# Splitting the first loads of a two-layer gated attention kernel, and a new order of its steps

## The chip, the cores and the metric

The kernel runs on the 8 cores of one Trainium2 chip, each core on its own eighth of the batch, with no exchange between them. The metric is the device time in microseconds of the slowest core. A core has five engines that run in parallel and wait for each other through semaphores: TensorE (PE, matmuls and transposes), VectorE (DVE), ScalarE (ACT), GpSimd (POOL), and SyncE (SP), which here only issues the loads and the stores.

## The reference

Cut to what matters. B is 4 batches of 64 tokens of width 512 for one core, x and ctx are [4, 64, 512].

```
x = x + tanh(g_xattn[0]) * attention0(layernorm(x), ctx)      # 16 heads with 4 mixed channels each, softmax over keys
x = x + tanh(g_ffn[0])   * ffn0(layernorm(x))                 # W plus 8 LoRA adapters
x = x + tanh(g_xattn[1]) * attention1(layernorm(x), ctx)      # see below
x = x + tanh(g_ffn[1])   * ffn1(layernorm(x))                 # W_up plus one of 4 LoRA experts, chosen by argmax

def attention1(q, c):         # per batch, "n" is the width 512, "c" the 64 tokens
    qh = softmax(Wq q, over the 64 of a head) / 8
    kh = softmax(Wk c, over n);  vh = Wv c
    context = kh vh^T  (per head)
    out = Wo (context^T qh) + bo
    return out / norm(out) * g * 8
```

`kh` of attention1 reads only ctx and the matrix Wk of block 1. It is the first real work of the kernel: its matmuls need values near the full precision of f32, so each operand is split into a high part (a rounded copy) and a low part (the rest), and the products of the parts are summed.

## The kernel before, in words

Each core holds its 256 tokens as 2 pairs of 2 batches, and four lists of step names set what an engine does, in order: `TENSOR`, `VECTOR`, `SCALAR` and `GPSIMD`. A fifth, `LOADS`, sets the order in which SP issues the DMAs. Every engine runs through its list and waits at each step for the semaphores of what the step reads, so a step that waits holds back all behind it on that engine. A step is named by a kind and its batch or pair. TensorE writes each step's result into one of 3 wide (2 banks) or 2 narrow (1 bank) PSUM regions; `place_tiles` gives them out in turn, and a step that reuses a region waits until the region's last reader is done.

The names that matter here:

- `ch0` to `ch3` (ScalarE) make the high parts of the context rows of batch 0 to 3, `cl0` to `cl3` (GpSimd) the low parts; both stand one above the other in 128 partitions of `c_split`. `kw` makes the high part of the key matrix on ScalarE (line 864), then its low part on VectorE (line 705).
- `kl<b><u>` are the key logits of batch b, half u: 4 matmuls on TensorE (lines 965 and 966), a maximum on VectorE (568), two exponentials on ScalarE (818). `kt` transposes them on TensorE (926) and copies them out (793 on ScalarE, 573 on VectorE). `kc` multiplies them with the context (983).
- `k` is the key projection of block 0 (941, 32 matmuls); it needs `wk` and `c_t`. `q0` and `q1` are the query projections (`wq`), `v0` and `v1` the value projections (`wv`), `xt0` and `xt1` the transposes of the normalised x before them. `vx` fills a constant tile on GpSimd (452, 455). `mx` and `bi` prepare mixing matrices and gated biases from `part`, `scalars` and `biases`; `th` is a tanh of the scalars.
- `lu` (904, ScalarE) scales the adapter matrix `lb0`; `lf0` and `lf1` use it later. `qw` splits the query matrix of block 1.
- In block 1 `xh0` to `xh3` (801, ScalarE) and `xl0` to `xl3` (423 or 637) split the normalised x of a batch, `ql` are query logits, `qs` their shift, exponential and denominator, `qp` the product on GpSimd (479), `qt` the transposes, `g0` and `g1` context matrices, `y` the outputs, `sq` the squared norms (909 on ScalarE), `rt` transposed scale factors.
- At the end `ut` transposes x for the last layer (926, copied by 793), `z` computes the gate (1195) and `u` and `ux` the last projection (1203 to 1219).

SP issues the loads without waiting, but for a few whose destination is still in use: `la` and `lb0` wait until `k` is computed, so all loads behind them wait too.

Of the kernel before, what the change touches and what calls it, by code (L numbers as in the profile page):

```python
# [23 lines left out]
B, S, D = 32 // CORES, 64, 512  # L24
# [51 lines left out]
CONTINUES = {"qs": "ql", "ux": "u", "mt": "sm"}
IN_FIRST_BANK = ("sq", "z", "zt")
# [113 lines left out]
def build(nc, t):  # L191
    with ExitStack() as ctx:
# [28 lines left out]
        const, part = sb("const", [P, CONST_W]), sb("part", [P, PART_W])  # L221
# [10 lines left out]
        wo_t = sb("wo_t", [P, KC, D])  # L232
# [26 lines left out]
        with ExitStack() as early:  # L259
# [98 lines left out]
        def _(sp):  # L358
            def load(name, dst, src):
                sp.dma_start(dst, src).then_inc(loaded[name], 16)  # L360

            def rows_of(name, pair):
                return t[name][columns(pair), :]

            whole = {"k1": k1, "const": const, "part": part, "c_t": c_t, "wk": wk_t, "wq": wq_t, "wv": wv_t, "wv1": wv1, "wo": wo_t,
                     "q1": q1, "gate": gate_t, "lora_up": lora_up, "la": la, "lb0": lb0_t, "wf": wf_t, "wu": wu_t}
            for name in LOADS:
                if name in ("la", "lb0"):
# [9 lines left out]
                if name in ("c0", "c1"):  # L378
                    load(name, c[:, int(name[1])], rows_of("c", int(name[1])))
# [102 lines left out]
        def _(dve):  # L482
# [215 lines left out]
            for step in VECTOR:  # L698
# [91 lines left out]
        def _(act):  # L790
# [67 lines left out]
            for step in SCALAR:  # L858
# [60 lines left out]
        def _(pe):  # L919
# [375 lines left out]
```

## Time and profile before

| | |
|---|---|
| median of 3 runs | 164.15 us (163.9 to 165.27) |
| the profiled execution's own time | 164.49 us |
| its span, slowest core (core 5) | 162.5 us; the other cores 159.6 to 161.0 us |
| PE busy | 144.9 us (89%) |
| DVE busy | 96.7 us (60%) |
| ACT busy | 79.9 us (49%) |
| POOL busy | 47.5 us (29%) |
| chain that ended last | PE 71%, DVE 12%, ACT 7%, issue 4%, DMA 3% |

The span runs from the first to the last instruction of the core; the profiled execution's time has 2.0 us around it. The chain that ended last is followed back from the last instruction, at each step to what released it, so its shares say what set the end. "issue" is time in which an engine waited for nothing that the profile shows.

```profile
PE   7369699999999999999799987799969997879993
DVE  0167691551007997729976468779886981719132
ACT  3335970076679971392106053328775479450300
PEclk9999999999999999999999999999999999995969
DMA  4999930940000000292000025000000000000001
```

These lines cut the span in 40 slices of 4.06 us; a digit is the busy share in tenths. TensorE is not full in the first five slices, while the DMA engines are.

### The profile page before, as it was taken

How to read it: one execution, taken by the hardware profiler on the slowest of the kernel's cores; microseconds unless marked ns; L12 is line 12 of the kernel's file. 1: busy time of each engine (PE TensorE's matmuls, PEld its weight loads, DVE VectorE, ACT ScalarE, POOL GpSimd, SP SyncE). 2: the span in 40 equal slices, each digit the busy share in tenths (PEclk: the TensorE clock that was granted, in tenths of full speed). 3: DMA queues.
4: the chain of work that ended last, by engine and by line, in shares of the span. 5: the costliest groups of instructions: out<-in, count | busy, mean ns of one | idle time of the engine just before them, and what ended most of it. 6: DMA issues, size and time to landing. Idle time of an engine off the chain costs nothing.

```text
span 162.5 us, 3043 instructions; the slowest of 8 cores (159.6 to 162.5 us)
## 1 busy us (share of the span) xinstructions
PE 144.9 (89%) x1170; PEld 108.5 (67%) x1170; DVE 96.7 (60%) x171; ACT 79.9 (49%) x132; POOL 47.5 (29%) x54
## 2 busy tenths in 40 slices
PE   7369699999999999999799987799969997879993
PEld 5147588388865888886348475456757666769791
DVE  0167691551007997729976468779886981719132
ACT  3335970076679971392106053328775479450300
POOL 8614017200000000000004313048789776031410
PEclk9999999999999999999999999999999999995969
DMA  4999930940000000292000025000000000000001
GB/s 83 227 310 248 281 95 0 328 140 0 2 4 0 0 0 2 52 420 52 0 4 0 4 28 230 0 0 0 6 0 0 4 2 0 4 2 0 32 32 65
DMA packets 4206, 10.80 MB, mean 66 GB/s; under 512 B 1216, under 2 KB 1984, under 8 KB 3424
## 3 DMA queue, kind: packets, MB, share of 16 engines
q1 hardware_dynamic: 4192, 10.61, 21.2%
q8 instruction: 9, 0.15, 0.4%
q14 instruction: 5, 0.04, 0.1%
HBM read 10.08 MB, written 0.52 MB: 65 GB/s over the span
## 4 chain that ended last, share of the span: by engine, by line
PE 71%; DVE 12%; ACT 7%; issue 4%; DMA 3%; SPq 0%; POOL 0%; ACTq 0%; DVEq 0%
PE ps_narrow L933 9%; PE ps_narrow L947 8%; PE ps_wide L926 7%; PE ps_narrow L1088 5%; PE ps_narrow L983 4%; PE ps_wide L941 4%; PE ps_wide L1203 4%; PE ps_wide L1026 3%; DVE attn L622 3%; DMA k<-in_k_dram 3%; PE ps_wide L1070 2%; PE ps_narrow L1002 2%; PE ps_narrow L926 2%; ACT ke L818 2%; PE ps_wide L955 2%
## 5 line engine op out<-in xcount | busy, mean ns | idle before, releaser
L442 POOL TENSOR_TENSOR rstd<-mv,eps 128x1 f32<-128x1 f32 x8 | 1.9, 240 | 84.8 <-issue 70.7
L479 POOL TENSOR_TENSOR q_exp<-q_exp,q_rden 128x1024 f32<-128x1024 f32 x8 | 15.3, 1921 | 10.4 <-DVE q_rden L657 10.3
L847 ACT ACTIVATE probs<-ps_wide 128x1024 f32<-128x1024 f32 x8 | 8.1, 1025 | 17.2 <-PE ps_wide L1033 17.2
L568 DVE TENSOR_REDUCE neg_max_k<-ps_wide 128x2 f32<-128x1024 f32 x8 | 9.8, 1222 | 9.4 <-PE ps_wide L966 9.4
L818 ACT ACTIVATE ke<-ps_wide,neg_max_k 128x512 f32<-128x512 f32 x16 | 10.8, 686 | 5.3 <-DVE neg_max_k L568 5.3
L560 DVE SCALAR_TENSOR_TENSOR kz_lo<-ps_wide,const,kz_hi 64x512 fp32r<-64x512 f32 x8 | 5.7, 747 | 12.7 <-ACT kz_hi L809 12.7
L590 DVE TENSOR_REDUCE neg_max<-ps_wide 128x16 f32<-128x1024 f32 x8 | 9.8, 1219 | 3.3 <-PE ps_wide L1013 3.3
L856 ACT ACTIVATE q_exp<-ps_wide 128x1024 f32<-128x1024 f32 x8 | 8.2, 1026 | 6.7 <-PE ps_wide L1070 6.7
L926 PE MATMUL ps_wide<-const,ke 128*128 128x128 f32 x64 | 8.5, 275 | 2.8 <-ACT ke L818 2.8
L926 PEld LDWEIGHTS ps_wide<-const,ke 128*128 128x128 f32 x64 | 7.1, 140 | 5.6 <-issue 2.7
L654 DVE TENSOR_REDUCE q_den<-q_exp 128x16 f32<-128x1024 f32 x8 | 9.6, 1204 | 1.2 <-ACT q_exp L856 1.2
L965 PE MATMUL ps_wide<-c_split,k_h 128*128 128x512 f32 x16 | 7.9, 497 | 2.5 <-DVE k_l L705 2.5
L648 DVE TENSOR_REDUCE q_max<-ps_wide 128x16 fp32r<-128x1024 f32 x8 | 9.5, 1204 | 1.0 <-PE ps_wide L1062 0.9
L793 ACT ACTIVATE q_t<-ps_wide 128x1024 f32<-128x1024 f32 x8 | 8.2, 1022 | 3.3 <-PE ps_wide L926 2.5
L926 PE MATMUL ps_wide<-const,q_exp 128*128 128x128 f32 x64 | 8.5, 276 | 1.1 <-POOL q_exp L479 1.0
L793 ACT ACTIVATE ke_t<-ps_wide 128x1024 f32<-128x1024 f32 x7 | 7.2, 1031 | 3.3 <-PE ps_wide L926 3.2
L926 PEld LDWEIGHTS ps_wide<-const,q_exp 128*128 128x128 f32 x64 | 6.9, 141 | 2.7 <-issue 1.3
L1061 PE MATMUL ps_wide<-q_h,x_split 128*128 128x512 f32 x16 | 7.1, 445 | 1.5 <-issue 1.5
L1088 PE MATMUL ps_narrow<-q_t,g_t 128*64 128x256 f32 x64 | 7.6, 383 | 0.4 <-ACT q_t L793 0.4
L983 PE MATMUL ps_narrow<-ke_t,c_t 128*64 128x512 f32 x32 | 7.3, 599 | 0.0
L947 PE MATMUL ps_narrow<-wo_t,attn_t 128*128 128x512 f32 x16 | 7.3, 596 | 0.0
L933 PE MATMUL ps_narrow<-xn_t,wq_t 128*128 128x256 f32 x32 | 7.2, 379 | 0.0
(156 smaller groups left out, 348.7 us busy)
## 6 DMA issues: line engine op xcount, KB each, us to landing
wk_t<-in_wk_dram SPq DMA_DIRECT2D x1, 1024.0 KB, 8.8
wv_t<-in_wv_dram SPq DMA_DIRECT2D x1, 1024.0 KB, 14.5
wq_t<-in_wq_dram SPq DMA_DIRECT2D x1, 1024.0 KB, 5.1
wf_t<-in_wf_dram SPq DMA_DIRECT2D x1, 1024.0 KB, 4.8
wo_t<-in_wo_dram SPq DMA_DIRECT2D x1, 1024.0 KB, 7.6
wu_t<-in_wu_dram SPq DMA_DIRECT2D x1, 1024.0 KB, 4.9
biases<-in_biases_dram SPq DMA_DIRECT2D x1, 514.0 KB, 12.2
c<-in_c_dram SPq DMA_DIRECT2D x2, 256.0 KB, 4.3
```

The lines of the kernel that those rows point to most:

```text
L479: signal(nc.gpsimd.tensor_tensor(*queries_and_denominators(buffer), ALU.mult), q_prob_ready[buffer])
L568: nc.vector.tensor_reduce(neg_max_k[:, b, 2 * u:2 * u + 2], region(step)[:], AX.X, ALU.max, negate=True).then_inc(kmax_ready, 1)
L590: own.link(nc.vector.tensor_reduce(neg_max[:, b, u], region(step)[:].rearrange("p a (x k) -> p (a x) k", k=S), AX.X, ALU.max, negate=True))
L648: nc.vector.tensor_reduce(q_max[:, buffer], region(step)[:].rearrange("p n (h d) -> p (n h) d", d=DH), AX.X, ALU.max, negate=True).then_in ...
L654: own.link(nc.vector.tensor_reduce(q_den[:, buffer], by_head(q_exp[buffer][:]), AX.X, ALU.add))
L793: empty(step, nc.scalar.activation(dst, src, ACT.Copy))
L818: exp = nc.scalar.activation(ke[:, u, jj], region(step)[:, jj], ACT.Exp, bias=neg_max_k[:, b, 2 * u + jj:2 * u + jj + 1], accum_out=den_k[ ...
L926: mm = nc.tensor.transpose(tile[:, columns(j)], src(j), ident)
L933: mm = nc.tensor.matmul(tile[:, columns(n, TOK)], w[:, k, columns(2 * int(number(step)) + n)], rhs[:, k, :], start=k == 0, stop=k == KC - 1)
L947: mm = nc.tensor.matmul(tile, lhs[:, k, :], rhs[:, k, :], start=k == 0, stop=k == KC - 1)
L983: mm = nc.tensor.matmul(tile[columns(b, S)], c_t[:, n, columns(2 * pair + b, S)], ke_t[:, b, n, :], start=n == 0, stop=n == KC - 1)
L1088: mm = nc.tensor.matmul(tile[columns(b, S), 0:D // 2], g_t[:, pair, b, j, :], q_t[:, b, j, columns(side, D // 2)], start=j == 0, stop=j == ...
```

## The change

The load of the first 128 context rows (`c0`) becomes two of 64 rows (`c0a`, `c0b`), the load of the key matrix (`k1`) two of 256 columns (`k1a`, `k1b`), and `kw` becomes `kw0` and `kw1`, one for each half of the columns, on ScalarE and on VectorE. `kl<b>0` reads only the first half. All five lists get a new order; the lists are shown whole, with the old ones.

```
 TENSOR
-kl00 kl01 kt00 kl10 kt01 kl11 kt10 kl20 kt11 k kl21 kc0 kt20 kl31 xt0 xt1 kl30 kt21 q1 kt31 q0 kt30 km kc1 qm v1 v0
-sm00 sm01 vm0 mt00 ss00 sm10 vm1 mt01 sm11 mt10 ss01 ss10 w0 mt11 ss11 sm20 lf0 mt20 w1 wt0 sm21 wt1 sm30 lf1 at0 mt21
-o0 ss20 ss21 mt30 ft0 w2 sm31 f0 mt31 ss30 ss31 w3 wt2 wt3 ql00 ql01 at1 qs00 o1 ql10 qs01 qt00 ft1 ql11 qs10 f1 qs11
-vo qt01 g0 g1 qt10 ql20 qt11 ql21 qs20 ql30 qs21 ql31 y00 qs30 qt20 qs31 y01 qt21 qt30 sq0 qt31 rt0 y10 y11 ut0 sq1 z0
+kl00 kl01 kt00 kl10 kt01 kl11 kt10 kl20 kt11 k kl21 xt1 kc0 xt0 kt21 kl31 kl30 kt20 q1 kt31 q0 kt30 km kc1 qm v0 v1
+sm00 sm01 vm1 mt00 sm10 ss00 vm0 mt01 sm11 mt10 ss01 ss10 w0 sm20 mt11 ss11 lf0 mt20 w1 wt0 wt1 sm21 lf1 at0 sm30 mt21
+o0 mt30 ss20 ss21 ft0 sm31 w2 f0 mt31 ss30 ss31 w3 wt2 wt3 ql00 ql01 at1 qs00 o1 qs01 ql10 qt00 ft1 ql11 qs10 f1 qs11
+vo qt01 g1 g0 qt10 ql20 qt11 ql21 qs20 ql30 qs21 ql31 y00 qs30 qs31 qt20 y01 qt21 sq0 qt30 qt31 rt0 y10 y11 ut0 sq1 z0
 rt1 u0 zt0 ux00 ut1 ux01 z1 u1 zt1 ux10 ux11
 VECTOR
-kw kl00 kl01 sx1 kt00 kl10 kl11 mx id kl20 bi sx0 n01 n00 kl21 k kl31 xt0 kl30 km qm sm00 mt00 sm01 sm10 mt01 mt10
-sm11 mt11 sm20 w0 mt20 lf0 wt0 wt1 sm21 lf1 mt21 sm30 o0 n10 mt30 sm31 w2 mt31 f0 n20 xl0 wt2 wt3 ql00 ql01 qs00 o1
-n11 ql10 qs01 ql11 qs10 f1 qs11 n21 g0 xl2 g1 ql20 ql21 qs20 ql30 ql31 qs21 qs30 qs31 yn0 rt0 n30 yn1 z0 rt1 n31 ux00
-z1 ux01 ux10 ux11
+kw0 kw1 kl00 kl01 kt00 kl10 sx1 kl11 kl20 sx0 mx n01 kl21 bi n00 k xt0 id kl31 kl30 km qm sm00 mt00 sm01 sm10 mt01
+mt10 sm11 w0 mt11 sm20 mt20 lf0 wt0 wt1 sm21 lf1 mt21 sm30 o0 n10 mt30 w2 sm31 mt31 f0 n20 xl0 wt2 wt3 ql00 ql01 qs00
+o1 n11 ql10 qs01 ql11 qs10 f1 qs11 n21 g1 xl2 g0 ql20 ql21 qs20 ql30 ql31 qs21 qs30 qs31 yn0 rt0 n30 yn1 z0 rt1 n31
+ux00 ux01 z1 ux10 ux11
 SCALAR
-ch0 kw ch1 kl00 ch2 th kl01 kl10 kt01 kl11 kt10 ch3 kt11 kl20 kc0 kl21 kt20 xt1 kt21 kl31 q1 kl30 kt31 kt30 q0 km kc1
-qm v1 lu v0 ss00 vm0 ss01 qw ss10 vm1 ss11 w1 at0 ss20 ss21 ft0 ss30 ss31 xh0 xh1 w3 at1 qs00 qs01 ft1 qt00 qs10 uw
-qs11 vo qt01 xh3 xh2 qt10 qt11 qs20 qs21 y00 qs30 qs31 qt20 y01 qt21 sq0 qt30 qt31 y10 y11 sq1 ut0 uh0 zt0 ut1 uh1 zt1
+ch0 kw0 ch1 kw1 kl00 kl01 th ch2 kt01 kl10 kl11 kt10 kl20 ch3 kt11 xt1 kl21 lu kc0 kt21 qw kl31 kt20 q1 kt31 kl30 kt30
+q0 km kc1 qm v0 v1 vm1 ss00 vm0 ss01 ss10 ss11 w1 at0 ss20 ss21 ft0 ss30 ss31 xh0 xh1 w3 at1 qs00 qs01 ft1 qs10 qt00
+uw qs11 vo qt01 xh2 qt10 xh3 qt11 qs20 qs21 qs30 qs31 y00 y01 qt20 qt21 sq0 qt30 qt31 y10 y11 ut0 sq1 uh0 zt0 ut1 uh1
+zt1
 GPSIMD
-vx cl0 cl1 i01 cl2 i00 b00 b01 cl3 i10 qw b10 i20 xl1 qp00 b11 ...
+cl0 vx cl1 cl2 i01 cl3 i00 b00 qw b10 i10 i20 xl1 b01 qp00 b11 ...
 LOADS
-c0 scalars k1 const c1 x1 wk c_t gate x0 biases part q1 wv wo1 la wq lora_up lb0 wv1 wf wo wu
+c0a c0b scalars k1a const k1b biases x1 c1 wk c_t part x0 q1 wq lb0 wo gate wv wv1 la lora_up wf wo1 wu

 # VECTOR, step kw
-                    dve.wait_ge(k1_hi_ready, 1)
-                    dve.wait_ge(loaded["k1"], 16)
-                    nc.vector.tensor_tensor(k1_l[:], k1[:], k1_h[:].bitcast(F32), ALU.subtract).then_inc(k1_lo_ready, 1)
+                    some = columns(n[0], D // 2)
+                    dve.wait_ge(k1_hi_ready, n[0] + 1)
+                    dve.wait_ge(loaded["k1a" if n[0] == 0 else "k1b"], 16)
+                    nc.vector.tensor_tensor(k1_l[:, some], k1[:, some], k1_h[:, some].bitcast(F32), ALU.subtract).then_inc(k1_lo_ready, 1)
 # SCALAR, step kw
-                    act.wait_ge(loaded["k1"], 16)
-                    nc.scalar.activation(k1_h[:], k1[:], ACT.Copy).then_inc(k1_hi_ready, 1)
+                    some = columns(n[0], D // 2)
+                    act.wait_ge(loaded["k1a" if n[0] == 0 else "k1b"], 16)
+                    nc.scalar.activation(k1_h[:, some], k1[:, some], ACT.Copy).then_inc(k1_hi_ready, 1)
 # SCALAR, step ch
-                    act.wait_ge(loaded[f"c{n[0] // 2}"], 16)
+                    act.wait_ge(loaded["c1" if n[0] >= 2 else "c0b" if n[0] else "c0a"], 16)
 # TENSOR, key_logits
-                if nth(f"kl{b}{u}") == 0:
-                    pe.wait_ge(k1_hi_ready, 1)
-                    pe.wait_ge(k1_lo_ready, 1)
+                pe.wait_ge(k1_hi_ready, u + 1)
+                pe.wait_ge(k1_lo_ready, u + 1)
```

## Rows read from the trace of the kernel before

**Rows 1.** The spans and mean granted clocks of the cores, the slowest core.
```profile
core 5: 162.5 us, clock 0.979
```
**Rows 2.** The chain of waits, core 5, until `k`: start, duration (us), what.
```profile
1.64 4.23 DMA k<-in_k_dram
...
5.90 0.64 ACT k_h L864
...
6.56 0.70 DVE k_l L705
...
7.40 0.77 PE ps_wide L965
...
8.59 0.43 PE ps_wide L965
...
9.48 1.24 DVE neg_max_k L568
...
10.74 1.46 ACT ke L818 x4
...
12.33 1.08 PE ps_wide L926 x8
...
13.44 1.22 DVE ke_t L573
```
**Rows 3.** The timeline of ScalarE, core 5: start, duration (us), instruction, idle before.
```profile
12.60 0.20 ACT L875 ACTIVATE tanh_g<-scalars 128x4 f32<-128x4 f32 x1
...
19.40 1.05 ACT L793 ACTIVATE ke_t<-ps_wide 128x1024 f32<-128x1024 f32 x1
```
**Rows 4.** The chain of waits, core 5, the step `k`.
```profile
20.74 6.94 PE ps_wide L941 x32
```
**Rows 5.** The view of the tile `c`: its two loads, issue to landing.
```profile
DMA to landing us min/median/max: 3.0/4.3/5.7
```
**Rows 6.** DMA issues: tile, engine, count, size, us from issue to landing.
```profile
wv_t<-in_wv_dram SPq DMA_DIRECT2D x1, 1024.0 KB, 14.5
...
c_t<-in_c_t_dram SPq DMA_DIRECT2D x1, 512.0 KB, 10.4
...
lb_t<-in_lb_dram SPq DMA_DIRECT2D x1, 256.0 KB, 5.2
```
**Rows 7.** Busy time by engine in a stretch; last: clock, DMA share, GB/s.
```profile
4.50:5.00 0.50, 0.38 (x1) 0.00 (x0) 0.00 (x0) 0.00 (x0) 0.32 (x2) 1.00 1.12 218
```
**Rows 8.** The timeline of GpSimd, core 5, the first steps.
```profile
1.76 2.03 POOL L452 MEMSET v_ext<- 128x2318 f32 x1
...
4.74 1.26 POOL L423 TENSOR_TENSOR c_split<-c,c_split 64x512 fp32r<-64x512 f32 x1 [0.18 <-POOL v_ext L455]
```
**Rows 9.** The timeline of SyncE, core 5: the issue of `c_t`.
```profile
3.99 0.43 SPq L360 DMA_DIRECT2D c_t<-in_c_t_dram  x1
```
**Rows 10.** The timeline of TensorE, core 5: the first matmuls of `v1`.
```profile
52.53 7.07 PE L933 MATMUL ps_narrow<-c_t,wv_t 128*128 128x256 f32 x32
```
**Rows 11.** The chain of waits, core 5, ahead of `ql20`.
```profile
119.68 1.46 issue
```
**Rows 12.** The timeline of ScalarE, core 5: `xh3` and `xh2` together.
```profile
118.77 1.28 ACT L801 ACTIVATE x_split<-xn 64x512 fp32r<-64x512 f32 x2 [0.23 <-DVE xn L502]
```
**Rows 13.** The timeline of GpSimd, core 5: `qp21`, `qp30`, `qp31`.
```profile
130.98 5.62 POOL L479 TENSOR_TENSOR q_exp<-q_exp,q_rden 128x1024 f32<-128x1024 f32 x3 [1.71 <-DVE q_rden L657]
```
**Rows 14.** The chain of waits, core 5, ahead of `y10` and of `z0`.
```profile
137.99 1.03 ACT q_t L793
...
144.24 0.18 ACT rnorm L909
144.42 0.50 ACT xn_t L793
...
145.05 1.05 PE ps_wide L1195 x8
```
**Rows 15.** The chain of waits of core 1, in `kl00`.
```profile
7.79 0.23 PE ps_wide L966
```

More of the change, by code:

```diff
@@ L58 @@
 VECTOR = """
-kw kl00 kl01 sx1 kt00 kl10 kl11 mx id kl20 bi sx0 n01 n00 kl21 k kl31 xt0 kl30 km qm sm00 mt00 sm01 sm10 mt01 mt10
-sm11 mt11 sm20 w0 mt20 lf0 wt0 wt1 sm21 lf1 mt21 sm30 o0 n10 mt30 sm31 w2 mt31 f0 n20 xl0 wt2 wt3 ql00 ql01 qs00 o1
-n11 ql10 qs01 ql11 qs10 f1 qs11 n21 g0 xl2 g1 ql20 ql21 qs20 ql30 ql31 qs21 qs30 qs31 yn0 rt0 n30 yn1 z0 rt1 n31 ux00
-z1 ux01 ux10 ux11
+kw0 kw1 kl00 kl01 kt00 kl10 sx1 kl11 kl20 sx0 mx n01 kl21 bi n00 k xt0 id kl31 kl30 km qm sm00 mt00 sm01 sm10 mt01
+mt10 sm11 w0 mt11 sm20 mt20 lf0 wt0 wt1 sm21 lf1 mt21 sm30 o0 n10 mt30 w2 sm31 mt31 f0 n20 xl0 wt2 wt3 ql00 ql01 qs00
+o1 n11 ql10 qs01 ql11 qs10 f1 qs11 n21 g1 xl2 g0 ql20 ql21 qs20 ql30 ql31 qs21 qs30 qs31 yn0 rt0 n30 yn1 z0 rt1 n31
+ux00 ux01 z1 ux10 ux11
 """.split()
 SCALAR = """
-ch0 kw ch1 kl00 ch2 th kl01 kl10 kt01 kl11 kt10 ch3 kt11 kl20 kc0 kl21 kt20 xt1 kt21 kl31 q1 kl30 kt31 kt30 q0 km kc1
-qm v1 lu v0 ss00 vm0 ss01 qw ss10 vm1 ss11 w1 at0 ss20 ss21 ft0 ss30 ss31 xh0 xh1 w3 at1 qs00 qs01 ft1 qt00 qs10 uw
-qs11 vo qt01 xh3 xh2 qt10 qt11 qs20 qs21 y00 qs30 qs31 qt20 y01 qt21 sq0 qt30 qt31 y10 y11 sq1 ut0 uh0 zt0 ut1 uh1 zt1
+ch0 kw0 ch1 kw1 kl00 kl01 th ch2 kt01 kl10 kl11 kt10 kl20 ch3 kt11 xt1 kl21 lu kc0 kt21 qw kl31 kt20 q1 kt31 kl30 kt30
+q0 km kc1 qm v0 v1 vm1 ss00 vm0 ss01 ss10 ss11 w1 at0 ss20 ss21 ft0 ss30 ss31 xh0 xh1 w3 at1 qs00 qs01 ft1 qs10 qt00
+uw qs11 vo qt01 xh2 qt10 xh3 qt11 qs20 qs21 qs30 qs31 y00 y01 qt20 qt21 sq0 qt30 qt31 y10 y11 ut0 sq1 uh0 zt0 ut1 uh1
+zt1
 """.split()
 GPSIMD = """
-vx cl0 cl1 i01 cl2 i00 b00 b01 cl3 i10 qw b10 i20 xl1 qp00 b11 i11 qp01 qp10 i21 qp11 xl3 uw qp20 qp21 qp30 qp31 i30
+cl0 vx cl1 cl2 i01 cl3 i00 b00 qw b10 i10 i20 xl1 b01 qp00 b11 i11 qp01 qp10 i21 qp11 xl3 uw qp20 qp21 qp30 qp31 i30
 ul0 i31 ul1
@@ L286, in build @@
         loaded = {n: sem("loaded_" + n) for n in (
-            "const", "part", "scalars", "biases", "k1", "c0", "c1", "c_t", "wk",
+            "const", "part", "scalars", "biases", "k1a", "k1b", "c0a", "c0b", "c1", "c_t", "wk",
             "x0", "x1", "wq", "wv", "wv1", "wo1", "q1", "wo", "la", "lb0", "wf", "gate", "lora_up", "wu")}
@@ L363, in rows_of @@
                 return t[name][columns(pair), :]
-            whole = {"k1": k1, "const": const, "part": part, "c_t": c_t, "wk": wk_t, "wq": wq_t, "wv": wv_t, "wv1": wv1, "wo": wo_t,
+            whole = {"const": const, "part": part, "c_t": c_t, "wk": wk_t, "wq": wq_t, "wv": wv_t, "wv1": wv1, "wo": wo_t,
                      "q1": q1, "gate": gate_t, "lora_up": lora_up, "la": la, "lb0": lb0_t, "wf": wf_t, "wu": wu_t}
@@ L377, in _ @@
                     load(name, whole[name][:], t[name])
-                if name in ("c0", "c1"):
-                    load(name, c[:, int(name[1])], rows_of("c", int(name[1])))
+                if name in ("k1a", "k1b"):
+                    some = columns("ab".index(name[2]), D // 2)
+                    load(name, k1[:, some], t["k1"][:, some])
+                if name in ("c0a", "c0b"):
+                    b = "ab".index(name[2])
+                    load(name, c[half(b), 0], t["c"][half(b), :])
+                if name == "c1":
+                    load(name, c[:, 1], rows_of("c", 1))
                 if name in ("x0", "x1"):
```

## The prediction

> **What bounds the kernel now.** I read the spans first: core 5 is the slowest [rows 1]. Then the chain of waits from its start: the reader sees that the first real work hangs on one load, the key matrix of block 1, that lands 4.23 us after its issue at 1.64, and then runs through ScalarE, VectorE and TensorE in turn until `k` at about 20.6 [rows 2, 4]. TensorE is idle for a good part of these 20 us. From `k` on it is full for 50 us and takes most of the chain, so whatever `k` starts earlier reaches the end, as long as nothing new stalls. Later the chain has a few holes. Two of them stand beside a changed order: 1.46 us ahead of `ql20` [rows 11], and ScalarE's square root ahead of the copy that `z0` waits for [rows 14].
>
> **The change, part by part.**
>
> *The key matrix.* Before: load landed at 5.87, ScalarE 0.64, VectorE 0.70, hand-overs, `kl00` at 7.40, so 1.53 us after the landing [rows 2]. A half of ScalarE's step costs between half, 0.32, and all of it, 0.64; a tiny one costs 0.20 [rows 3], which I take as fixed: 0.20 + 0.22 = 0.42. VectorE's half lies between 0.35 and 0.70, likewise 0.42. With 0.18 of hand-overs `kl00` starts 1.02 after `k1a` lands.
>
> When does `k1a` land? It is issued fourth, and loads are issued 0.47 us apart (the eighth at 3.99 [rows 9], the third at 1.64), so at 2.11. With the 3.0 us that the first load of `c` took [rows 5] it lands at 5.1; with the 4.23 of the whole key matrix, at 6.34, later than now. The queue was busy around 5 us, at 218 GB/s [rows 7], so bytes should count: 128 KB less in front of the landing are 0.6 us less, 5.27, and I add 0.1 for packets of 1 KB in place of 2 KB: 5.4. `kl00` then starts at 6.42, 0.98 earlier; the ends are 1.28 and 0.04 earlier.
>
> The Trainium skill ("DMA: Bandwidth & Descriptors", Rules for kernel authors) speaks against this part: two transfers to disjoint partition halves are not worth it, since both go over the same 16 engines one after the other. Its fit of 2.0 us plus the bytes at 436 GB/s (Anatomy of one DMA) would take only 0.3 us off `k1a`, issued 0.47 later, an estimate of 0.34 us of gain at `kl00` (1.53 less 1.02 less 0.17). The trace disagrees on the size: it has 3.0 and 4.23 us for two loads of the same 256 KB [rows 2, 5], so what stands in front matters more than a fixed time.
>
> *The context rows.* `c0a` and `c0b` add one issue of 0.47 us, counted above. `c0` landed by 3.73, so `c0a` at latest then; `ch0` ends by 4.4, `cl0` takes 1.26 [rows 8] and is now ahead of `vx`, so it is done by 5.7 and covers nothing of the 6.42. Behind it `vx` (2.03 and 0.71 with its ones) and `cl1` (1.26) end at 9.7. `kl10` needs that at 12.2: 2.5 us to spare. If that cover were gone, each us would go into `kl10`.
>
> *From `kl00` to `k`.* I lay the new order out with durations of [rows 2, 3], from 6.42. `kl00` ends at 8.5 (as before, 2.06 later), its maximum at 9.75, its exponentials at 11.25. `kl01` follows on VectorE until 11.2 and, now directly, on ScalarE until 12.7 (`ch2` and `th`, 0.8 us, stand behind it, not before). `kt00` 11.4 to 12.45, copied by VectorE until 13.7; `kl10` on TensorE to 13.3; its maximum 13.7 to 14.95. `kt01` to 14.35, copied by ScalarE until 15.35, before `kl10`'s exponentials (until 16.8). `sx1` is now on VectorE behind that maximum, 0.9, then `kl11`'s maximum until 17.1, exponentials until 18.55, the copy of `kt10` 1.05 [rows 3] until 19.6. `k` takes that region: 19.74 against 20.57, **0.83 us earlier**. The new order alone is worth -0.15; it hands the load's gain on. Ends: -0.11 (landing at 6.34) and 1.13 (5.1).
>
> *Loads that move back.* `biases`, 514 KB, and `c1` now stand ahead of `wk` and `c_t`, so 514 KB more before `c_t`, which landed at 14.4 [rows 6, 9]. At 218 GB/s that is 2.4 us: 16.8, and `k` needs it at 19.7. Hidden with 2.9 us. `x0` and `part` are needed after 20. `wq` is issued without a wait, early. `wv` now stands behind `lb0`, `wo` and `gate`; issued near 27, at its old 14.5 us [rows 6] it lands at 41.5 and is read at 51.7 (52.53 before [rows 10]). Cost nothing.
>
> *`lu` moves forward*, from behind `v1` to behind `kl21`, with `kc0`, `kt21`, `qw` and `kl31` queued behind it on ScalarE. `lb0` is issued when `k` is done: 19.74 + 6.94 = 26.7 [rows 4]. With 4.23 [rows 2] to 5.2 us [rows 6] it lands at 30.9 to 31.9. The copy of `kc0` can't run before 32.1 (`kc0`'s own matmuls), and the first step of TensorE that would feel it is `kt20` at 35.7, by which `kt21` has to be copied (1.05, before it `kc0` 0.6 and `lu` 0.8). So `lb0` may land until 33.2. Hidden, with 1.3 us.
>
> *60 to 105 us.* `w0` goes ahead of `mt11` on VectorE, `sm10` ahead of `ss00` and others. Between the maxima VectorE sets the pace and does the same work. Taken as 0; bounds one pass of VectorE over a full tile either way, 1.24 [rows 2].
>
> *`xh2` ahead of `xh3`.* `ql20` waits 1.46 us [rows 11] for VectorE's low part, which waits for `xh2`, the second half of 1.28 us [rows 12]. Now it is the first: 0.64 earlier, less 0.15 because VectorE is in `g1` until 119.6: **0.5**. What it hands on: `ql20` to the maxima, to the three products of GpSimd that start when VectorE's denominator is there, not when GpSimd is free [rows 13]. They end in the copy of `qt31` that `y10` waits for [rows 14]. ScalarE then has `y00` and `y01` ahead of `qt20`, some 0.05 against it: **0.45**. Ends 0 (the longer run of GpSimd's split of `wu` eats it) and 0.64.
>
> *`ut0` ahead of `sq1`.* The copy of `ut0` ran at 144.42 behind the square root, which waited for its matmuls until 144.24; `z0` started at 145.05 [rows 14]. The copy's source was done at 143.4 and ScalarE free at 143.7, so it goes to 143.75: **0.6**. Ends 0 and 0.67. `rt1` then comes 0.6 after its input is ready.
>
> Sum: 0.83 + 0 + 0.45 + 0.6 = 1.9 us. The profiled execution, 164.49 (162.5 of span and 2.0 around it), becomes 162.6. The median of the runs is 164.15, 0.34 lower, so 162.3 (162.25).
>
> **The rivals.**
>
> B: *the halves land no earlier.* For it: the issue 0.47 later, and `k1a` behind the scalars as before, with only the first context rows ahead of them; in that sense the change does half of what its name says. Against: the busy queue [rows 7]. With 0 to 0.2 at `k` the rest stays: 164.15 - 1.05 - 0.1 = 163.0. The rule of the Trainium skill on partition halves ("DMA: Bandwidth & Descriptors", Rules for kernel authors) would put the time here.
>
> C: *the late swaps don't pay*, since GpSimd or the next engine is late next; the start alone gives 164.15 - 0.83 = 163.3.
>
> D: *the clock.* Core 5 took 0.43 us for each matmul of `kl00` and `kl01`, core 1 took 0.23 [rows 2, 15], that is 512 columns at 1.2 and at 2.4 GHz. Both had stood idle some 2.5 us after the warm-up matmuls, so the gap doesn't settle it, but it gets shorter. If all cores have the high level in `kl00`, 4 x 0.2 = 0.8 us more: 161.4.
>
> E, slower: *`lu` holds ScalarE.* The place is ScalarE's list behind `kl21`; it decides from 6.5 us after the issue of `lb0`, and each us beyond goes into `kt20` and all behind it. At 14.5 us, the slowest landing of the trace [rows 6], it costs 8.0: 164.15 - 1.9 + 8.0 = 170.3. It takes 8.4 us to be slower than before. Against: nothing is ahead of `lb0` in the queue then.
>
> **How the numbers follow.** My forecast 0.42, B 0.20, C 0.14, D 0.14, E 0.04, and 0.06 for a slower end that no step above explains. About 1% (1.6 us, below 162.5) is what a measurement of this kernel can tell from no change. Of my forecast two thirds lie under 162.5 (0.28), all of D (0.14), and 0.06 of B and C together: faster 0.48. Slower 0.08: E and a part of the unexplained. The rest is within 1%: 0.44. The range: the low end is D with 0.6 us of the bounds, 160.9; the high end is C with the loss bound of the start and of the middle in part, 163.9.
>
> **What would show it.** `kl00` at 6.2 to 6.6 and `k` near 19.7 on core 5 (step one; at 7.3 and 20.6 it is B); `lu` without an idle time that a DMA ends; `c_t` landed before 17.5; the wait ahead of `ql20` at 0.9 to 1.0 us; the copy of `ut0` ahead of the square root and `z0` less than 0.3 us after `ut0`'s matmuls allow it. I am wrong if ScalarE waits for `lb0`, if `k` waits for `c_t`, or if the second half shows a hole longer than its equal of before.

## The result and the profile after

The changed kernel takes 162.32 us in the median of 4 runs (161.31 to 162.84), beside 164.24 us for the kernel before on the same chip: ratio 0.988, interval 0.983 to 0.992. Forecast were 162.3 us and a range of 160.9 to 163.9. The total came out as said, but by luck: of the four terms that were added up, two came out at or near nothing in the stages, and more than half of the gain has causes that the prediction did not have. An execution in which one die's cores show a lower clock, which makes it some per cent longer, is left out of every mean and ratio here.

The spans of the changed kernel, core by core, with the mean granted clock:

```profile
core 0: 160.0 us, clock 0.998
core 1: 158.0 us, clock 0.998
core 2: 160.2 us, clock 0.974
```

Before, the slowest core had 162.5 us [rows 1]. From here on, line numbers of kernels with the changed start are some 8 higher than those of the kernel before. The chain of waits of core 2, the slowest one after, from the issue of the second half of the key matrix to `k` (start, duration, what):

```profile
3.54 4.87 DMA k<-in_k_dram
8.43 0.42 ACT k_h L873
8.88 1.02 DVE k_l L713
9.90 1.15 DVE neg_max_k L575
11.07 1.46 ACT ke L826 x4
...
12.66 1.94 PE ps_wide L935 x8
...
22.25 6.91 PE ps_wide L950 x32
```

The same view of core 1, the fastest, on which another load holds the chain:

```profile
4.92 9.23 DMA c<-in_c_dram
...
14.17 0.47 ACT c_split L809
...
14.71 0.52 ACT ke_t L801
...
15.61 1.44 ACT ke L826 x4
...
20.05 3.02 PE ps_wide L950 x14
```

So the chain, which before hung on one load [rows 2], now hangs on the late half of the same matrix (core 2) or on `c1` (core 1). The first matmul of `k` starts at 22.1 and 19.9 us on these cores (the chain's piece begins where the one before it ends, some 0.15 us later); in the mean of all eight at 21.11, before at 21.21. Core 2 is the extreme of the eight: its second half landed at 8.41, those of the others between 6.3 and 7.7.

The same view of core 2 from the hole ahead of `ql20` to `z0`, the counterpart of [rows 11, 14]:

```profile
120.95 1.46 issue
...
144.10 0.59 PE ps_narrow L935 x4
144.69 0.79 PE ps_wide L1195 x8
145.48 0.13 issue
145.61 1.05 PE ps_wide L1203 x8
```

The hole ahead of `ql20` is as long as before, to the hundredth. At the end, L935 is `ut0`, L1195 is here `sq1` and L1203 `z0` (1187 and 1195 in the kernel before): TensorE goes from `ut0` through `sq1` to `z0` and waits only 0.13 us.

By stage, in the profiled executions, from the first matmuls of the named steps. From `k` on, the cores of one kernel agree within some 0.03 us, except where TensorE's clock is low, and the table has their common value; the two rows ahead of that are means of the eight cores:

| stage, us | before | after |
|---|---|---|
| start to `kl00` | 7.35 | 6.68 |
| `kl00` to `k` | 13.86 | 14.43 |
| `k` to `vm` | 40.22 | 40.08 |
| `vm` to `o0` | 20.80 | 20.69 |
| `o0` to `ql20` | 39.54 | 39.54 |
| `ql20` to `y10` | 18.01 | 18.03 |
| `y10` to `z0` | 5.90 | 5.18 |
| `z0` to `z1` | 6.47 | 6.72 |

These sum to 0.1 (start) + 0.25 (middle) + 0.46 (end) = 0.8 us. The measured 1.9 has two more parts, found by the experiments: stretches of low clock in the last stage, and time that lies outside the spans.

### The profile page after: what moved, and what is told of

Its sections match the earlier page's. It is cut to its first block, busy times and chain, and to the rows that moved or that the text cites. A ratio compares the mean times of both kernels' runs of the same rounds, so it can differ in the third digit from the quotient of the medians.

```text
span 160.0 us, 3054 instructions; the slowest of 8 cores (158.0 to 160.2 us)
## 1 busy us (share of the span) xinstructions
PE 144.0 (90%) x1170; PEld 107.7 (67%) x1170; DVE 98.5 (62%) x172; ACT 80.9 (51%) x133; POOL 47.3 (30%) x54
## 4 chain that ended last, share of the span: by engine, by line
PE 72%; DVE 11%; ACT 6%; issue 5%; DMA 2%; SPq 1%; POOL 0%; ACTq 0%; DVEq 0%
PE ps_narrow L956 9%; PE ps_narrow L942 9%; PE ps_wide L935 8%; PE ps_narrow L991 4%; PE ps_wide L950 4%; PE ps_narrow L1096 3%; DVE attn L629 3%; PE ps_wide L973 3%; PE ps_wide L1078 3%; PE ps_narrow L935 3%; PE ps_wide L974 3%; PE ps_narrow L1010 2%; PE ps_wide L1211 2%; PE ps_wide L964 2%; PE ps_wide L1034 2%
## 5 line engine op out<-in xcount | busy, mean ns | idle before, releaser
L470 POOL TENSOR_TENSOR x<-x,biases 128x512 f32<-128x512 f32 x4 | 5.1, 1282 | 56.6 <-DVE xn L506 50.8
L935 PE MATMUL ps_wide<-const,ke 128*128 128x128 f32 x64 | 9.7, 302 | 2.8 <-ACT ke L826 2.8
L935 PEld LDWEIGHTS ps_wide<-const,ke 128*128 128x128 f32 x64 | 8.6, 159 | 4.6 <-issue 2.1
L973 PE MATMUL ps_wide<-c_split,k_h 128*128 128x512 f32 x16 | 8.4, 527 | 1.9 <-DVE k_l L713 1.9
L430 POOL TENSOR_TENSOR c_split<-c,c_split 64x512 fp32r<-64x512 f32 x4 | 5.1, 1287 | 14.1 <-ACT c_split L809 13.9
L935 PE MATMUL ps_wide<-const,q_exp 128*128 128x128 f32 x64 | 8.5, 275 | 0.8 <-POOL q_exp L486 0.8
L935 PEld LDWEIGHTS ps_wide<-const,q_exp 128*128 128x128 f32 x64 | 7.0, 140 | 2.3 <-issue 1.9
L974 PE MATMUL ps_wide<-c_split,k_l 128*128 128x512 f32 x16 | 7.7, 481 | 0.0
```

Source lines behind the costliest of these rows:

```text
L935: mm = nc.tensor.transpose(tile[:, columns(j)], src(j), ident)
```

## The experiments

Each kernel was profiled in one execution, but every run lists the span of every core. The mean of the eight spans over all runs is the steadiest number here: for the kernel before 160.42 us (37 runs, standard error 0.06), for the changed one 159.22 (4 runs, 0.2). Times are medians, ratios are against the kernel before on the same chip.

**The start alone.** The loads, the halves and the orders until `qm` of the changed kernel; behind that the old orders (cut).

```
-... v1 lu v0 ... qw ...          (ScalarE, before)
+... kl21 lu kc0 kt21 qw ... qm | v1 v0 ss00 vm0 ...   (behind | as before)
+c0a c0b scalars k1a const k1b biases x1 c1 wk c_t ...  (loads)
```

> The changed kernel's loads, halves and step order up to qm, with the old order behind it. Before, k starts at 21.2 us (mean of the 8 cores) and the span ends 138.9 us after k where no matmul runs at the low clock level late; after the whole change 21.1 and 138.1. Theory 1 (the start of the change gives almost nothing at k, the gain is in the late swaps): k at 21.0 to 21.2, k to end 138.8 to 138.9, the time within 0.5 us of before. Rival (the start gives what was forecast, 0.83 us, and the profile of the change was an unlucky draw of clock levels): k at 20.4 or earlier, the time 0.6 to 1.0 us under before.

163.87 us, ratio 0.9999 (0.997 to 1.003), mean span 160.22 (10 runs, standard error 0.08): 0.20 us less, and nothing of it in the time. `kl00` started at 6.88, `k` at 20.82 in the mean. The forecast of 0.83 us at `k` falls; how much of it is left is worked out below.

**The end's swap alone.** The kernel before with one exchange on ScalarE:

```
-y10 y11 sq1 ut0 uh0
+y10 y11 ut0 sq1 uh0
```

> The kernel before with one swap on ScalarE, the copy of ut0 ahead of the square root of pair 1. Theory 1: z0 starts 0.71 us sooner after y10 (5.18 in place of 5.89), z0 to z1 grows from 6.47 to 6.72, since the transposes rt1 then wait for the scale factors, and the end is 0.46 us earlier. Rival (the growth of z0 to z1 comes from another swap, ux01 ahead of z1 on VectorE): z0 to z1 stays at 6.47 and the end is 0.71 us earlier.

163.96 us, ratio 0.9989 (0.995 to 1.003), mean span 159.80 (10 runs, standard error 0.09), 0.62 us less than before. The stages are those of the changed kernel: `y10` to `z0` 5.18, `z0` to `z1` 6.72. So 0.71 us come from this swap and 0.25 go back in the next stage. What goes back is seen on ScalarE, core 2 of the changed kernel (timeline: start, duration, instruction):

```profile
144.87 0.60 ACT L801 ACTIVATE xn_t<-ps_narrow 128x512 f32<-128x512 f32 x1
145.52 0.18 ACT L918 ACTIVATE rnorm<-ps_wide 128x8 f32<-128x8 f32 x1
145.59 0.62 ACT L909 ACTIVATE xn_hi<-xn_t 128x512 fp32r<-128x512 f32 x1
```

The square root now waits behind the copy, VectorE's `yn1` behind it, and `rt1` is the step that `u0` has ahead of it.

**`xh2` first.** The kernel before with `xh2 qt10 xh3 qt11` in place of `xh3 xh2 qt10 qt11` on ScalarE.

> The kernel before with one swap on ScalarE, xh2 and qt10 ahead of xh3. Theory 1 (VectorE's low part starts earlier but runs together with GpSimd's product of qp11 and takes as much longer): it starts near 119.6 after a k at 20.6, takes about 1.4 us in place of 0.96, k to ql20 stays at 100.57 us. Rival (the wait ahead of ql20 is set by ScalarE's order): it takes 0.96 us or less and k to ql20 is 100.1 us.

163.79 us in the one run, the hole ahead of `ql20` 1.46 us. No gain: this step of the forecast (0.45) falls. The reason is on VectorE and GpSimd. First the kernel before, core 5 (timeline of GpSimd, then of VectorE):

```profile
118.44 2.05 POOL L479 TENSOR_TENSOR q_exp<-q_exp,q_rden 128x1024 f32<-128x1024 f32 x1 [0.62 <-DVE q_rden L657]
...
120.09 0.96 DVE L637 TENSOR_TENSOR x_split<-xn,x_split 64x512 fp32r<-64x512 f32 x1 [0.51 <-ACT x_split L801]
```

then the changed kernel, core 2 (timelines of ScalarE, GpSimd and VectorE):

```profile
120.04 0.63 ACT L809 ACTIVATE x_split<-xn 64x512 fp32r<-64x512 f32 x1 [0.23 <-DVE xn L509]
...
119.71 2.05 POOL L486 TENSOR_TENSOR q_exp<-q_exp,q_rden 128x1024 f32<-128x1024 f32 x1 [0.62 <-DVE q_rden L664]
...
120.88 1.44 DVE L644 TENSOR_TENSOR x_split<-xn,x_split 64x512 fp32r<-64x512 f32 x1
```

VectorE's `xl2` began sooner, relative to the work around it, and took 1.44 us in place of 0.96. (With `xh2` first alone it took 1.44 us too.) GpSimd's product ended at 118.44 + 2.05 = 120.49 and at 119.71 + 2.05 = 121.76; `xl2` ended at 121.05 and 122.32, both times 0.56 us later. So it looks as if it can't get on until GpSimd's product is through; the next experiment tests that.

**GpSimd's product out of the way.** The changed kernel with one exchange on GpSimd:

```
-qp10 i21 qp11 xl3 uw
+qp10 i21 xl3 qp11 uw
```

> The changed kernel with xl3 ahead of qp11 on GpSimd, so that GpSimd stands still while VectorE makes the low part xl2. Theory 1 (the two engines' passes with two inputs in SBUF slow each other): xl2 takes 0.69 us in place of 1.44 and ql20 starts 0.75 us sooner after k, at 99.6 us; what it gives back in qt11 and later is open. Rival (xl2 is slow for its operands' partitions): it takes 1.4 us again.

168.73 us in the one run. `o0` to `ql20` took 38.80 us in place of 39.54, and `xl2` and the first matmul of `ql20` are, on core 1 (timelines of VectorE and TensorE):

```profile
118.58 0.69 DVE L644 TENSOR_TENSOR x_split<-xn,x_split 64x512 fp32r<-64x512 f32 x1
...
119.37 0.47 PE L1069 MATMUL ps_wide<-q_h,x_split 128*128 128x512 f32 x1 [0.71 <-issue]
```

With no product beside it, it takes 0.69 us, and the hole is 0.71: the cause is shown. The price, which the expectation had left open, is far larger than the gain: `xl3` waits for `xh3`, so `qp11` came late and TensorE stood idle (same core, timelines of GpSimd and TensorE):

```profile
121.87 1.90 POOL L486 TENSOR_TENSOR q_exp<-q_exp,q_rden 128x1024 f32<-128x1024 f32 x1
...
123.91 1.94 PE L935 MATMUL ps_wide<-const,q_exp 128*128 128x128 f32 x8 [3.37 <-POOL q_exp L486]
```

Behind the idle 3.37 us the clock was low (0.50 from 123 to 129 us), and `ql20` to `y10` took 23.6 us in place of 18.0.

**`c1` ahead of the biases.** Only the order of the loads changes:

```
-c0a c0b scalars k1a const k1b biases x1 c1 wk c_t ...
+c0a c0b scalars k1a const k1b c1 biases x1 wk c_t ...
```

> The changed kernel with the load c1 issued right behind k1b, ahead of biases and x1. Theory 1 (the late c1, landed at 14.1 to 14.3 us, holds ch2 and so the copy of kt01 and kl10's exponentials on ScalarE): c1 lands by 10 us, no idle time of ScalarE ends with it, and k starts 0.2 to 0.4 us earlier on cores whose first logits run like core 1 of the changed kernel (k at 19.9), to 19.5 to 19.7; mean over cores 20.8. Rival (the clock level and k1b set k): k unchanged at 21.1 in the mean, time within 0.3 us of the changed kernel.

162.39 us, ratio 0.9919 (0.988 to 0.996), mean span 159.01 (8 runs): 0.2 us less than the changed kernel's, within the scatter. `c1` landed by 10.3 us and no idle time of ScalarE ends with it any more, but `k` began at 20.84 in the mean. `c1` alone is not what holds `k`.

**The key matrix's second half and `c1` ahead.** `c0a c0b k1a k1b scalars c1 const x1 biases wk ...`

> The changed kernel with the loads in the order c0a, c0b, k1a, k1b, scalars, c1, const, x1, biases. Theory 1: k1a lands near 5.1, k1b by 6, kl00 starts at 6.1 to 6.4, kl01 never waits, c1 lands by 9.5; k at 20.3 to 20.6 in the mean, 0.5 us or more under the changed kernel. Rival (the clock level of TensorE in the first logits sets k): kl00 and kl01 early, but k at 20.9 to 21.1.

161.02 us, ratio 0.9798 (0.973 to 0.986), mean span 157.74 (4 runs), `k` at 19.93 in the mean. The lost part of the start is here. Measured again, below, it was less fast.

**Whole loads.** The changed kernel with `c0` and `k1` as one load each and the steps in halves: `c0 scalars k1 const biases x1 c1 wk ...`

```
-  act.wait_ge(loaded["k1a" if n[0] == 0 else "k1b"], 16)
+  act.wait_ge(loaded["k1"], 16)
```

> The changed kernel with c0 and k1 loaded whole (order c0, scalars, k1, const), the splitting steps still in halves. Theory 1 (halves bring kl00 earlier but kl01 later, since k1b stands behind const): the two ScalarE steps on the key matrix start together at 5.8 to 6.1 and 6.5 to 6.8 us, kl00 at 6.8 to 7.2 in place of 6.7, and k starts no later than with halves, 20.9 to 21.1 in the mean. Rival (halving is worth what it brings at kl00): k 0.3 us later than in the changed kernel, 21.4.

162.59 us, ratio 0.9865 (0.981 to 0.992), mean span 158.92 (4 runs). `kl00` 0.2 us later, at 6.86, and `k` not later at all, 20.09. The halved loads buy nothing that reaches `k`. `kl00` is that close because the steps on ScalarE and VectorE are still in halves: the whole matrix landed at 5.77 in the mean, the first half in the changed kernel at 5.64.

**More warm-up.** `WARM_UP = 7` in place of 4, for the clock in `kl00`.

> The changed kernel with 7 warm-up matmuls in place of 4, so that TensorE works until kl00 (at 0.95 us for each at the low level they end at 7.7, at the high level from 5 us on at 6.4). Theory 1 (the low level in kl00, kl01 and kl10, 0.43 us for a matmul in place of 0.23, is what eats the gain): all cores run kl00 and kl01 at 0.23 us, k starts at 19.5 to 20 in the mean, the time 1.0 to 1.5 us under the changed kernel. Rival (the low level comes from the granted clock, whatever TensorE did before): as many cores at 0.43 us, k up to 0.5 us later by the longer warm-up.

Only two of its four runs count: ratio 0.9797 (0.973 to 0.986). They don't settle a question of 0.8 us in the time. The trace does settle what TensorE did. Core 0 with 7 warm-ups, then core 2 of the changed kernel with 4 (timeline of TensorE; L1103 are the warm-ups):

```profile
1.10 5.66 PE L1103 MATMUL ps_narrow<-z_sel 128*128 128x256 f32 x14 [1.10 <-POOL z_sel L422]
7.11 0.47 PE L973 MATMUL ps_wide<-c_split,k_h 128*128 128x512 f32 x1 [0.36 <-DVE k_l L713]
```

```profile
1.09 3.78 PE L1103 MATMUL ps_narrow<-z_sel 128*128 128x256 f32 x8 [1.09 <-POOL z_sel L422]
6.46 0.47 PE L973 MATMUL ps_wide<-c_split,k_h 128*128 128x512 f32 x1 [1.59 <-DVE k_l L713]
10.04 0.77 PE L973 MATMUL ps_wide<-c_split,k_h 128*128 128x512 f32 x1 [2.42 <-DVE k_l L713]
```

With 7 warm-ups TensorE stood idle at most 0.96 us ahead of `kl00`, and the matmuls of `kl00` and `kl01` followed each other at 0.23 us on all eight cores. With 4 it had stood idle 1.55 to 2.33 us, `kl00` ran at 0.43 us a matmul on four of eight cores and `kl01` on all eight. So the low level of these two steps follows what TensorE did before, and the rival of this experiment falls. `kl00` began at 6.86 and `k` at 20.31 in the mean, 0.8 us before the changed kernel's, not the 19.5 to 20 expected: on two cores `kl10` was at 0.43 us, and on two more matmuls behind 18.5 us were.

**The late orders alone.** After these runs it was open where the rest of the gain came from: the start gave nothing to the time, the one swap of the end hardly anything. The kernel before with all orders from `vo` on:

```
-vo qt01 g0 g1 ... y00 qs30 qt20 qs31 y01 qt21 qt30 sq0      (TensorE)
+vo qt01 g1 g0 ... y00 qs30 qs31 qt20 y01 qt21 sq0 qt30
-xh3 xh2 qt10 qt11 ... y00 qs30 qs31 qt20 y01 ... sq1 ut0    (ScalarE)
+xh2 qt10 xh3 qt11 ... qs30 qs31 y00 y01 qt20 ... ut0 sq1
-g0 xl2 g1 ... ux00 z1 ux01                                  (VectorE)
+g1 xl2 g0 ... ux00 ux01 z1
```

> The kernel before with the changed orders from vo on alone (g1 ahead of g0, xh2 ahead of xh3, qs31 ahead of qt20, sq0 ahead of qt30, ut0 ahead of sq1, ux01 ahead of z1); loads and everything ahead as before. Theory 1 (the late order also keeps the last stage out of the stretches of low clock, 1.53 us each): ql20 as before, z0 0.7 us earlier, z0 to z1 0.25 us longer, and none or one of the eight cores with a stretch of 0.43 us matmuls behind y10; k to the end 138.4 us on the slowest core, 1.5 to 3 us less than before, and the time 162.4 to 163.0, ratio 0.990 to 0.994. Theory 2 (which cores fall into such a stretch is chance and has nothing to do with the order): 0.46 us from the copy of ut0 and no more, two or three cores of eight with a stretch, time 163.7, ratio 0.997.

162.43 us, ratio 0.9888 (0.983 to 0.995), mean span 159.60 (6 runs). This is the time of the whole change, with the old loads and the old start, and with `k` as late as before (21.4). None of its cores had a stretch behind `y10` in which matmuls ran at the low clock.

What such a stretch is, by core 5 of the next kernel, which has the old end (timeline of TensorE, then busy times and clock by window; the last three numbers are the granted clock, the DMA share and GB/s):

```profile
144.28 1.05 PE L1195 MATMUL ps_wide<-gate_t,xn_t 128*128 128x36 f32 x8 [0.85 <-ACT xn_t L793]
...
145.77 0.78 PE L1203 MATMUL ps_wide<-wu_hi,xn_hi 128*128 128x256 f32 x2
```

```profile
146.00:148.00 2.00, 2.00 (x11) 2.00 (x11) 1.90 (x5) 0.00 (x0) 0.14 (x1) 0.50 0.00 0
```

A granted clock of 0.50 is 1.2 GHz; at 2.4 GHz these pairs take 0.40 us. The stage takes 8.02 us in place of 6.48. TensorE had been idle for 0.85 us ahead of `z0`, as it was on core 0 of the same execution, which had no such stretch. I counted such stretches behind `y10` in the profiled executions: 13 on 40 cores without all the late orders (before, start alone, end's swap alone, `xh2` first, middle alone), 3 on 64 cores with them (eight kernels). The kernel with GpSimd's product out of the way has the late orders too and is not among the eight, as its clock fell earlier already; it had 4 on 8 cores, so with it the count is 7 on 72. At 1.53 us each, 13 on 40 and 3 on 64 are 0.5 and 0.07 us in the mean of the cores. The mean span of this kernel says the same: 0.82 us less than before, 0.46 of it by the stages above, 0.36 left. That the late orders do it is measured; which of them, and by what, is not told apart: the end's swap alone takes the 0.85 us of idle time away and still had two such stretches on eight cores. In the mean span that swap alone gives 0.62 of the 0.82 us, and the 0.20 left for the other late orders is about its error. That the time is 1.5 us lower here than with the swap alone has its larger part outside the spans: the time lies 2.64 us above the longest span there, 1.79 here.

**The middle alone.** The kernel before with the orders between `qm` and `vo`:

```
-km kc1 qm v1 v0 sm00 sm01 vm0 mt00 ss00 sm10 vm1 ...   (TensorE)
+km kc1 qm v0 v1 sm00 sm01 vm1 mt00 sm10 ss00 vm0 ...
-sm10 mt11 sm20 w0 mt20 lf0 ...                         (VectorE, around w0)
+w0 mt11 sm20 mt20 lf0 ...
```

> The kernel before with the changed orders of all engines between qm and vo alone (v0 ahead of v1, vm1 ahead of vm0, sm10 ahead of ss00, w0 ahead of mt11 and the rest up to f1). Theory 1 (the 0.25 us between k and the second half come from these orders): k to vm 40.1 in place of 40.2 us, k to o0 60.8 in place of 61.0, and ql20 at 100.3 in place of 100.6 from k. Theory 2 (they come from the orders and loads of the start, which leave less work open at k): 40.2, 61.0 and 100.6 as before.

163.86 us in the one run; `k` to `vm` 40.11, to `o0` 60.79, `ql20` at 100.33 from `k`. So the 0.25 us come from these orders, not from the start. The single run's time is no test of them.

**Whole loads in the better order**, and the halves in it once more: `c0 k1 scalars c1 const x1 biases wk ...` and `c0a c0b k1a k1b scalars c1 const x1 biases wk ...`

> The changed kernel with the context rows of pair 0 and the key matrix loaded whole, and in the load order c0, k1, scalars, c1, const, x1, biases, wk and on; the steps stay in halves. Theory 1 (the gain of the start is that of the load order: the key matrix and c1 ahead of what nobody needs yet; halves buy nothing): kl00 at 6.3 to 6.6 and k at 19.7 to 20.0 in the mean of the cores, time 160.8 to 161.6, as with halves in this order. Theory 2 (halves and early loads add up): kl00 0.3 us or more later than with halves in this order, k too, 161.4 to 162.0 with the halves under it.

> The changed kernel with the load order c0a, c0b, k1a, k1b, scalars, c1, const, x1, biases, wk and on, once more, beside the version with whole loads. Theory 1: kl00 at 6.35 and k at 19.9 in the mean of the cores, time 161.0 to 161.6, within 0.3% of whole loads. Theory 2 (halves and early loads add up): 0.3 to 0.6 us under whole loads. If its 161.0 of the first time was luck with the clock of the early stage, it comes out at 162 now.

Whole: 161.71 us, ratio 0.9845 (0.979 to 0.990), mean span 157.81 (6 runs), `kl00` at 6.24 and `k` at 19.25. Halves: 162.04 us, ratio 0.9838 (0.978 to 0.990), mean span 158.04 (5 runs), `kl00` at 6.24 and `k` at 19.84. The bounds of both, 161.6 us at most, were missed; the 161.02 of the first four runs flattered the halves. In mean span halves and whole loads are the same; `k`, in one execution each, came 0.6 us earlier with whole loads. Both versions have mean spans 1.2 to 1.5 us under the changed kernel's and the lowest times measured here, though against the changed kernel's ratio, 0.988, the intervals overlap. With the whole load right behind `c0`, core 7 (chain):

```profile
1.18 2.94 DMA k<-in_k_dram
...
4.14 0.42 ACT k_h L869
```

It lands at 4.12; before, behind the scalars, at 5.87 [rows 2].

## Why the prediction was right in its sum and wrong in its steps

**The key matrix**, `kl00` 0.98 earlier: half right. `kl00` started at 6.68 in the mean, 0.67 us earlier. ScalarE's half took 0.42 and VectorE's 0.43 as taken, and these halved steps are most of the gain. The landing was mis-sized: forecast 5.4, 0.47 earlier than the whole matrix; the first half landed at 5.64 in the mean of eight cores, the whole one before at 5.83. Over all profiled executions with either start it is 5.75 (24 cores) against 5.83 (40 cores). One reason is the issue: on core 2 `k1a` was issued at 2.59, not at 2.11, since the issue ahead of it took 0.58 us, not 0.43, and the two before that 1.19 together (timelines of SyncE and ScalarE, core 2):

```profile
0.73 1.19 SPq L361 DMA_DIRECT2D c<-in_c_dram  x2
1.97 0.58 SPq L361 DMA_DIRECT2D scalars<-in_scalars_dram  x1
2.59 0.43 SPq L361 DMA_DIRECT2D k<-in_k_dram  x1
...
5.44 1.97 SPq L361 DMA_DIRECT2D wk_t<-in_wk_dram  x1
...
5.44 0.42 ACT L873 ACTIVATE k_h<-k 128x256 fp32r<-128x256 f32 x1 [1.46 <-DMA k<-in_k_dram]
```

**From `kl00` to `k`** the gain shrank further: 0.83 us were forecast at `k`, 0.1 measured in this pair of executions and 0.20 in the spans. I laid the order out without asking when `k1b` lands, with `kl00`'s maximum on VectorE at 8.5. But the second half stands ahead of that maximum in VectorE's list. `k1b`, issued behind `const`, landed at 8.41 on core 2; VectorE's half then took 1.02 us, because GpSimd worked on `cl1` beside it (0.43 on the seven other cores, on which it began ahead of `cl1`), and the maximum began at 9.90 in the chain. On the other cores the maximum began between 8.0 and 8.9, near the layout, and on three of them `kl01` waited 0.4 to 0.9 us for the late half. Timelines of VectorE and GpSimd, core 2:

```profile
5.89 0.43 DVE L713 TENSOR_TENSOR k_l<-k,k_h 128x256 fp32r<-128x256 f32 x1 [5.89 <-ACT k_h L873]
8.88 1.02 DVE L713 TENSOR_TENSOR k_l<-k,k_h 128x256 fp32r<-128x256 f32 x1 [2.56 <-ACT k_h L873]
...
8.36 1.26 POOL L430 TENSOR_TENSOR c_split<-c,c_split 64x512 fp32r<-64x512 f32 x1 [0.17 <-POOL v_ext L462]
```

ScalarE's second half began at 6.7 to 8.4 us on the eight cores. In the same way I had put the cost of `c1`, moved behind 514 KB of biases, at nothing, and had looked at `c_t` instead. `c1` landed at 14.15 on core 1, and `ch2` stands ahead of the copy of `kt01` and of `kl10`'s exponentials on ScalarE; the laid out end of these was 16.8, the measured one 17.05. With `k1b` and `c1` ahead of what nobody needs yet, `k` came 1.2 us earlier.

The third part is TensorE's pace, and it is the largest. The layout had `kl10` at 0.23 us a matmul, as on core 5 before; in the changed kernel five of eight cores ran it at 0.43, wholly or in part, and there the copy of `kt01` waited for TensorE and not for `c1`. On cores 1 and 4, which ran fast from `kt00` on, `k` began at 19.89 and 19.85, near the 19.74 laid out. As the pace differs from core to core and from execution to execution, the single pair of profiles says little. All profiled executions, sorted by it (start of `k`, us):

| start | all cores | `kl10` at 0.23 us | `kl10` at 0.43 us, at least in part |
|---|---|---|---|
| old (5 kernels) | 21.27 | 20.44 (9 cores) | 21.51 (31 cores) |
| changed (3 kernels) | 20.80 | 20.21 (12 cores) | 21.40 (12 cores) |
| changed, `k1b` and `c1` ahead (2 profiles) | 19.88 | 18.82 (8 cores) | 20.95 (8 cores) |

So the changed start is worth 0.47 us at `k` over all of them (standard error some 0.24), of which 0.1 to 0.2 at the same pace; the rest is that more cores ran `kl10` fast. The better order of the loads is worth 0.45 to 1.4 us more at the same pace.

**Loads that move back, `lu`:** right in that `c_t`, `wv` and `lu` cost nothing; the landing of `c_t` was mis-sized. It was issued at 7.46 and landed at 18.4 on core 2 (16.8 forecast, and 17.5 named as the latest), on the others up to 19.2, still ahead of `k`. ScalarE did wait for `lb0`, which the prediction named as a sign of error, on four of eight cores, but only 0.45 to 0.57 us, within the slack (timeline of ScalarE, core 2):

```profile
33.32 0.72 ACT L913 ACTIVATE lb_t<-lb_t,part 128x512 f32<-128x512 f32 x1 [0.49 <-DMA lb_t<-in_lb_dram]
```

**The middle**, forecast as 0: 0.25 us, by the middle alone. In the chain the wait behind the first pair of `sm` is 0.14 us in place of 0.24; this is one of the places, the others I did not name one by one.

**`xh2` ahead of `xh3`**, 0.45 forecast: 0. The step failed where I took VectorE's pass of `xl2` as a constant. Its low end, 0, was given another reason (the split of `wu`); the measured one is the product of GpSimd.

**`ut0` ahead of `sq1`**, 0.6 forecast: 0.71 at `z0`, 0.46 at `z1`. The sentence that `rt1` comes late was there, without a price; the price was 0.25.

**The sum** agrees by luck: what the start and `xh2` lack is made up by three parts that were not forecast, the middle, the late stretches of low clock, and time outside the spans. By mean spans: start 0.20, late orders 0.82, by stages the middle 0.25, together 1.27, and the mean span of the changed kernel is 1.20 under that of before. That the time fell by 1.9 has one more part. The time lies above the longest of the eight spans by 2.68 us in the mean of the 37 runs of the kernel before, and by 1.85 in the 4 of the changed one (1.79 in the late orders alone, 2.64 in the end's swap alone, 2.02 in the start alone). These 0.8 us lie outside what the trace shows. The changed kernel with other loads, measured with 4 to 8 runs each, lies at 2.0 to 2.3, so a part of the 0.8 may be the draw of four runs. What causes them stays open.

**Rivals.** C (the late swaps don't pay, the start does) is turned round: the start hardly pays, the late orders do. B (the halves land no earlier) is near the truth for the load: the first half landed 0.1 to 0.2 us before the whole matrix had, `k` gained 0.1 in the pair of profiles, and on core 5 itself `kl00` and `k` were at 7.20 and 21.50, as late as the prediction's own sign has them for B. `kl00` came earlier in the mean by the halved steps. Whole and halved loads give the same mean span in both orders, 158.92 against 159.22 and 157.81 against 158.04. The Trainium skill's rule that two transfers to disjoint partition halves don't pay ("DMA: Bandwidth & Descriptors", Rules for kernel authors) agrees with these runs as to the context rows, which are split by partitions; the key matrix is split by columns. D (the clock) named `kl00` at the high level on all cores: it was at 0.43 us on four of eight. But the clock did decide much, in `kl10` and in the last stage, and 7 warm-ups bring what D named, with `k` 0.8 us before the changed kernel's and 0.5 us before the mean of the changed start. E did not come.

Of the signs named, `z0` behind `ut0` came as said and no hole of the second half grew; `kl00` and `k` on core 5, the landing of `c_t`, the wait ahead of `ql20` and the idle time ahead of `lu` did not.

## What to carry to other kernels

When a load is split, ask for the landing of the second part and for what stands behind its first use in each engine's list; the order of the loads was worth over 1 us of mean span here and the split of the loads nothing that could be measured. A pass of VectorE over two SBUF tensors is no constant: look at what GpSimd does in the same window before pricing it. Where the slowest of eight cores counts, stretches of low clock on one or two cores set the time, and the mean of all cores' spans over all runs tells parts apart that the time doesn't.

## What the runs showed of the hardware

**VectorE blocked by GpSimd.** `xl2` takes 0.69 us alone and, when GpSimd's product began first, ends 0.56 us behind that product's end, whenever it started (0.96 and 1.44 us). The Trainium skill ("SBUF — State Buffer", SBUF: two separate sides) calls the port pair shared by the two an exclusive lock, held for the whole instruction, also between a VectorE operation with two SBUF inputs and a GpSimd operation that reads SBUF; the rows agree, but for an estimated 0.13 us of work (0.69 less 0.56) that got done while the product ran. VectorE's half of the key matrix shows the same: 0.43 us alone, and on the four cores, in four profiled executions, on which it began while `cl1` ran, 0.62 to 1.20 us, each time to 0.28 us behind the end of `cl1`.

**Two kinds of slow matmul.** In the late stretch the pace of 1.2 GHz goes with a granted clock of 0.50. In the early stage it doesn't always. The halves in the better order, core 5 against core 3 of the same execution (chain; then the window of core 5):

```profile
13.66 0.43 PE ps_wide L973
```

```profile
12.05 0.24 PE ps_wide L973
```

```profile
10.00:15.00 5.00, 3.82 (x14) 2.98 (x13) 2.54 (x3) 3.51 (x10) 0.97 (x1) 1.00 0.76 245
```

Core 5 took 0.43 us for a matmul while the profile granted it 1.00. `k` began at 21.84 there and at 19.10 on core 3, and only 0.7 us of that was there at `kl00`. So the pace of the early stage must be read from the durations, and it is the largest difference between cores of one execution. On core 2 of the changed kernel the granted clock was 0.50 from 10 to 14 us, at the same 0.43. With 7 warm-ups in place of 4, and so almost no idle time ahead, no core had the slow pace in `kl00` and `kl01`. Which cores get it with 4 was not found.
